# Graph attention layers: the first eight iterations written out instead of three, in another order

### What is the reference?

```python
mask = adj.astype(f32) + eye(n) > 0
for l in range(3):
    si = x @ attn_w[l, :d]
    sj = x @ attn_w[l, d:]
    scores = si[:, :, None] + sj[:, None, :] + attn_b[l]
    scores = where(scores >= 0, scores, 0.2 * scores)
    attn = softmax(where(mask, scores, -inf), axis=-1)
    h = layernorm(x + einsum('bij,bjd->bid', attn, x), g1[l], beta1[l])
    ff = gelu(h @ W1[l] + b1[l], approximate=False) @ W2[l] + b2[l]
    x = layernorm(h + ff, g2[l], beta2[l])
out = layernorm(x_in + x)
```

### What was edited?

Every engine's head is rewritten and now reaches to the end of iteration 7; the loops start at 8. The fixed iterations from 8 on, the tail and all functions are as before. Of the head itself:

- SyncE loads the attention weights first, and the bias columns and W1 of layer 0 ahead of more of x; W1 of layers 1 and 2 follow each other.
- PE calls `columns` first; the products of beta1 with W1 of layer 0 (`shift_through_w1(0)`) stand ahead of the first attention product, and only three calls of `scores` instead of four stand ahead of the first `hidden`.
- DVE does fewer pairs' dot products, masks and row maxima ahead of the first `gl`, and brings them up between the slices of the iterations that follow.
- The waits of POOL on other engines' progress that stood only for order are gone, and its calls are spread over eight iterations.

The core of the diff: SyncE, PE and DVE up to the first slices, and one loop.

```diff
@@ SyncE
+            load_attn()
             load_x(0)
-            load_attn()
             load_adj(0)
+            load_columns()
+            load_adj(1)
             load_x(1)
-            load_adj(1)
+            load_w1(0)
             load_x(2)
-            load_columns()
-            load_w1(0)
             store_mask(0)
...
             load_x(3)
             load_w1(1)
-            load_adj(3)
-            store_mask(1)
+            load_w1(2)
             transpose_p_high(1)
             load_w2(0)
-            load_w1(2)
+            transpose_p_low(1)
             transpose_n_high(0)
+            load_adj(3)
+            transpose_n_low(0)
@@ PE
             pe.wait_ge(s_ident, 1)
+            columns()
             scores(0)
-            columns()
             scores(1)
-            scores(2)
+            shift_through_w1(0)
+            pe.wait_ge(s_b1, 1)
             aggregate(0, 0)
             aggregate(0, 1)
-            pe.wait_ge(s_y, T * 1)
-            shift_through_w1(0)
+            scores(2)
             pe.wait_ge(s_y, T * 1)
             shift_through_w1(1)
-            scores(3)
             pe.wait_ge(s_b1, 1)
             pe.wait_ge(s_y, T * 1)
             shift_through_w1(2)
+            pe.wait_ge(s_b1, 3)
+            aggregate(1, 0)
             pe.wait_ge(s_whi, 1)
             pe.wait_ge(s_w1lo, KD)
             hidden(0, 0)
-            pe.wait_ge(s_b1, 3)
-            aggregate(1, 0)
+            scores(3)
             hidden(0, 1)
             aggregate(1, 1)
             hidden(0, 2)
-            scores(4)
             hidden(0, 3)
...
-            for u in range(3, U):
+            for u in range(8, U):
@@ DVE
             residual(0, 0)
             residual(0, 1)
             layer_norm1_stats(0)
+            row_max(2)
+            denominator(1)
+            row_bias(2)
+            node_dots(3, 1)
+            negative_max(2)
             node_dots(3, 0)
-            row_max(2)
...
+            add_bias(1)
+            add_bias(2)
+            residual(1, 0)
+            make_mask(3)
+            p_low(2)
+            denominator(2)
             row_bias(3)
...
             row_max(3)
-            add_bias(1)
-            negative_max(3)
-            add_bias(2)
-            node_dots(4, 1)
-            denominator(2)
-            make_mask(4)
-            node_dots(4, 0)
-            residual(1, 0)
             gl(0, 0)
```

More of the change, by code:

```diff
@@ L347, in _ @@
             load_w1(1)
-            load_adj(3)
-            store_mask(1)
+            load_w1(2)
             transpose_p_high(1)
             load_w2(0)
-            load_w1(2)
+            transpose_p_low(1)
             transpose_n_high(0)
+            load_adj(3)
+            transpose_n_low(0)
+            load_rows()
+            transpose_p_high(2)
+            load_x(4)
             store_mask(2)
-            transpose_p_low(1)
+            transpose_p_low(2)
+            load_x(5)
             store_mask(3)
-            transpose_n_low(0)
@@ L358, in _ @@
-            load_x(4)
             load_adj(4)
-            load_rows()
-            load_x(5)
-            transpose_p_high(2)
+            transpose_n_high(1)
+            transpose_n_low(1)
+            load_adj(5)
+            load_w2(1)
+            transpose_p_high(3)
             store_mask(4)
-            transpose_p_low(2)
             load_x(6)
-            transpose_n_high(1)
-            load_adj(5)
+            transpose_p_low(3)
+            transpose_n_high(2)
             load_adj(6)
-            transpose_n_low(1)
@@ L370, in _ @@
-            transpose_p_high(3)
-            load_late_rows()
-            transpose_p_low(3)
+            transpose_n_low(2)
             store_mask(5)
[L374 to L378, removed]
             transpose_p_high(4)
             transpose_p_low(4)
+            load_late_rows()
             transpose_n_high(3)
+            load_adj(7)
             transpose_n_low(3)
-            store_mask(6)
@@ L384, in _ @@
-            store_mask(7)
+            load_x(7)
+            load_adj(8)
             transpose_p_high(5)
             load_x(8)
-            load_adj(8)
-            load_w2(2)
-            transpose_p_low(5)
+            transpose_p_low(5)
+            load_adj(9)
+            transpose_n_high(4)
+            store_mask(6)
+            transpose_n_low(4)
+            load_w2(2)
+            transpose_p_high(6)
+            transpose_p_low(6)
+            load_x(9)
+            store_mask(7)
@@ new lines, in _ @@
+            transpose_n_high(5)
+            transpose_n_low(5)
+            store_mask(8)
+            transpose_p_high(7)
+            transpose_p_low(7)
+            load_x(10)
+            transpose_n_high(6)
+            load_x(11)
+            store_mask(9)
+            load_adj(10)
+            transpose_n_low(6)
+            transpose_p_high(8)
+            transpose_p_low(8)
+            transpose_n_high(7)
+            load_x(12)
+            transpose_n_low(7)
+            transpose_p_high(9)
@@ L391, in step @@
+            transpose_p_low(9)
+            store_mask(10)
+            load_adj(11)
+            load_adj(12)
+            load_adj(13)
+            transpose_n_high(8)
+            transpose_n_low(8)
+            transpose_p_high(10)
+            store_mask(11)
+            store_mask(12)
+            transpose_p_low(10)
+            load_x(13)
             def step(u):
@@ L408, in step @@
                     store_out(u - 2)
-            for u in range(3, U + 1):
+            for u in range(8, U + 1):
                 step(u)
@@ L517, in _ @@
             project(0, 2)
+            hidden(0, 6)
             aggregate(2, 0)
-            hidden(0, 6)
+            hidden(0, 7)
+            project(0, 3)
+            scores(4)
+            project(0, 4)
             aggregate(2, 1)
-            project(0, 3)
-            project(0, 4)
-            hidden(0, 7)
             project(0, 5)
@@ L529, in _ @@
             hidden(1, 2)
-            scores(5)
             hidden(1, 3)
             project(1, 0)
-            aggregate(3, 0)
             hidden(1, 4)
-            aggregate(3, 1)
             project(1, 1)
@@ L538, in _ @@
             project(1, 2)
+            aggregate(3, 0)
+            scores(5)
+            aggregate(3, 1)
             hidden(1, 6)
@@ L547, in _ @@
             hidden(2, 2)
+            project(1, 7)
+            hidden(2, 3)
             scores(6)
-            project(1, 7)
-            aggregate(4, 0)
-            hidden(2, 3)
             project(2, 0)
@@ L554, in _ @@
             project(2, 1)
+            aggregate(4, 0)
             hidden(2, 5)
@@ L557, in _ @@
             hidden(2, 6)
+            project(2, 3)
             aggregate(4, 1)
-            project(2, 3)
+            project(2, 4)
             hidden(2, 7)
-            project(2, 4)
+            project(2, 5)
+            hidden(3, 0)
+            project(2, 6)
+            hidden(3, 1)
+            project(2, 7)
+            aggregate(5, 0)
+            hidden(3, 2)
+            aggregate(5, 1)
+            hidden(3, 3)
+            project(3, 0)
+            scores(7)
+            hidden(3, 4)
@@ new lines, in _ @@
+            project(3, 1)
+            hidden(3, 5)
+            project(3, 2)
+            hidden(3, 6)
+            project(3, 3)
+            hidden(3, 7)
+            project(3, 4)
+            hidden(4, 0)
+            project(3, 5)
+            hidden(4, 1)
+            project(3, 6)
+            hidden(4, 2)
+            project(3, 7)
+            hidden(4, 3)
+            scores(8)
+            project(4, 0)
+            hidden(4, 4)
+            project(4, 1)
+            aggregate(6, 0)
@@ new lines, in _ @@
+            hidden(4, 5)
+            project(4, 2)
+            aggregate(6, 1)
+            hidden(4, 6)
+            project(4, 3)
+            hidden(4, 7)
+            project(4, 4)
+            hidden(5, 0)
+            project(4, 5)
+            hidden(5, 1)
+            project(4, 6)
+            hidden(5, 2)
+            project(4, 7)
+            scores(9)
+            hidden(5, 3)
+            project(5, 0)
+            hidden(5, 4)
+            aggregate(7, 0)
+            hidden(5, 5)
@@ new lines, in _ @@
+            aggregate(7, 1)
+            project(5, 1)
+            project(5, 2)
+            hidden(5, 6)
+            project(5, 3)
+            hidden(5, 7)
+            project(5, 4)
+            hidden(6, 0)
+            project(5, 5)
+            hidden(6, 1)
+            project(5, 6)
+            project(5, 7)
+            hidden(6, 2)
+            scores(10)
+            hidden(6, 3)
+            hidden(6, 4)
+            project(6, 0)
+            aggregate(8, 0)
+            project(6, 1)
@@ new lines, in _ @@
+            hidden(6, 5)
+            aggregate(8, 1)
+            project(6, 2)
+            hidden(6, 6)
+            project(6, 3)
+            hidden(6, 7)
+            project(6, 4)
+            hidden(7, 0)
```

(456 more changed lines are left out.)

12 lines of the change are left out of this document (1 added, 11 removed).

### Where does the old version spend its time?

The page is one execution under the profiler, slowest core; times in us unless marked ns, Lnnn a source line. Parts: engine busy times, 40 slices in busy tenths (PEclk is TensorE's granted clock), DMA queues, the critical chain, the costliest instruction groups (busy, mean ns, idle before and its releaser), DMA issues.

```text
span 1218.7 us, 24892 instructions
## 1 busy us (share of the span) xinstructions
PE 1175.4 (96%) x8353; PEld 831.3 (68%) x8353; DVE 1004.8 (82%) x3326; ACT 1020.3 (84%) x1846; POOL 823.3 (68%) x628
## 2 busy tenths in 40 slices
PE   2999999999999999999999999999999999999995
PEld 1867666767676777677676767776777767677663
DVE  7889898988888788878778887888898898887655
ACT  4699878888888888888888888888999999999663
POOL 1466766576666657566665666576878888887876
PEclk9699999999999999999999999999999999999998
DMA  7874643455222222333322223322344354444421
GB/s 250 227 179 102 158 85 87 96 125 93 53 61 53 54 53 61 53 53 60 62 53 53 62 53 53 53 62 56 85 98 94 91 119 96 87 105 96 111 58 66
DMA packets 248748, 107.15 MB, mean 88 GB/s; under 512 B 204936, under 2 KB 240812, under 8 KB 248620
## 3 DMA queue, kind: packets, MB, share of 16 engines
q1 hardware_dynamic: 248620, 105.57, 39.6%
HBM read 42.62 MB, written 12.58 MB: 45 GB/s over the span
## 4 chain that ended last, share of the span: by engine, by line
PE 84%; DVE 1%; POOL 1%; issue 0%; ACT 0%; ACTq 0%; POOLq 0%; DVEq 0%
PE f_bank L467 37%; PE f_bank L455 37%; PE xb L442 9%; PE s_bank L428 1%; POOL stage L1235 0%; POOL x_store L1226 0%; POOL x_store L1230 0%; DVE g_lo L940 0%; DVE stage L1177 0%; DVE x_store L1169 0%; DVE bs L919 0%; DVE x_store L951 0%; DVE x_store L1156 0%; DVE bs L1181 0%; DVE bs L1159 0%
## 5 line engine op out<-in xcount | busy, mean ns | idle before, releaser
L467 PE MATMUL f_bank<-w_hi,g_hi 128*128 128x256 bf16 x1532 | 417.6, 273 | 1.8 <-DVE g_lo L940 1.3
L467 PE MATMUL f_bank<-w_hi,g_lo 128*128 128x256 bf16 x1532 | 417.6, 273 | 0.0
L467 PE MATMUL f_bank<-w_lo,g_hi 128*128 128x256 bf16 x1532 | 417.6, 273 | 0.0
L940 DVE TENSOR_TENSOR g_lo<-f_bank,g_hi 128x512 bf16<-128x512 f32 x384 | 262.4, 684 | 85.9 <-ACT g_hi L663 85.2
L655 ACT ACTIVATE f_bank<-f_bank,cols 128x512 f32<-128x512 f32 x384 | 252.6, 658 | 95.6 <-PE f_bank L455 95.0
L455 PE MATMUL f_bank<-nt_hi,w_hi 128*128 128x512 f16 x768 | 291.7, 380 | 2.5 <-DVE g_lo L940 2.3
L455 PE MATMUL f_bank<-nt_lo,w_hi 128*128 128x512 f16 x768 | 291.6, 380 | 0.0
L455 PE MATMUL f_bank<-nt_hi,w_lo 128*128 128x512 f16 x768 | 291.6, 380 | 0.0
L663 ACT ACTIVATE g_hi<-f_bank 128x512 bf16<-128x512 f32 x384 | 227.3, 593 | 55.9 <-PE f_bank L467 53.0
L1226 POOL TENSOR_TENSOR x_store<-x_store,g_row 128x1024 f32<-128x1024 f32 x47 | 151.0, 3213 | 132.3 <-DVE x_store L951 132.3
L467 PEld LDWEIGHTS f_bank<-w_hi,g_hi 128*128 128x128 bf16 x1532 | 149.8, 98 | 57.6 <-issue 3.1
(11 more groups left out here) (85 smaller groups left out, 2025.3 us busy)
## 6 DMA issues: line engine op xcount, KB each, us to landing
x_store<-in_x SPq DMA_DIRECT2D x16, 512.0 KB, 4.7
stage<-in_adj SPq DMA_DIRECT2D x16, 512.0 KB, 5.4
mask<-mask_store SPq DMA_DIRECT2D x32, 256.0 KB, 2.9
stage<-in_x SPq DMA_DIRECT2D x16, 512.0 KB, 4.0
out<-stage SPq DMA_DIRECT2D x15, 512.0 KB, 3.2
x_store<-in_L_gnn_W SPq DMA_DIRECT2D x6, 1024.0 KB, 8.1
mask_store<-mask SPq DMA_DIRECT2D x16, 256.0 KB, 2.9
pt_hi<-p_hi SPq DMA_TRANSPOSE x48, 3.0
```

The costliest lines, as they stand in the source:

```text
L467: mm = pe.matmul(f2_bank[:, t, :], a[q % 3][:, t * P:(t + 1) * P], b[:, l, c, :], start=(c == 0 and i == 0 and t % 2 == 0), stop=(c == FC ...
L940: dve.tensor_tensor(g_lo[q % 3][:], f1_bank[q % NB1][:], g_hi[q % 3][:], ALU.subtract)\
```

### How fast was the old version?

| | |
|---|---|
| median of 3 runs | 1219.52 us (1219.15 to 1221.13) |
| profiled execution | 1220.39 us, span 1218.7 us |
| PE busy | 1175.4 us (96%) |
| DVE busy | 1004.8 us (82%) |
| ACT busy | 1020.3 us (84%) |
| POOL busy | 823.3 us (68%) |
| mean granted TensorE clock | 0.986 |

### Did it help?

The kernel now needs 0.55% more time.

The change made the kernel slower. The median went from 1219.15 us to 1227.1 us (1224.46 to 1227.34), a ratio of 1.0055 with a 95% interval of 1.0038 to 1.0072. The profiled executions took 1220.39 us before and 1224.46 us after, with spans of 1218.7 and 1222.7 us, so the traces show 4.0 of the 7.95 us; the other four executions of after took 1227.06 to 1227.34 us.

A forecast was written before the change was run, and what follows sets the result against it. PE was taken to bound the kernel once the iterations run, busy all 24.00 us. The head's 4 to 5 us and 3 of 5.2 us lost later made some 7.5 us: 1212 us, 8 times in 10 between 1205 and 1219.

The forecast's parts named there:

- The end moves by as much as PE reaches iteration 8 sooner or later, and nothing else counts: Loop from iteration 8 on: unchanged, so the end shifts only by when PE reaches iteration 8.
- The head ahead of the first products gains 4 to 5 us: PE's head: 6.3 us of products and 1.09 us of scores leave; 4 to 5 us net at the first project.
- Of the 5.2 us that PE lost between 60 and 180 us, 3 come back: PE's losses at 60 to 80 us (1.30) and 140 to 160 us (3.94): spreading the leads regains 3 us.
- the way to the other side: Iterations 3 to 7: irregular orders make gl late, 2.5 us in each of five, 1224 us; slower by over 0.2%: 0.12.
- Spreading the leads over eight iterations fits into DVE's 3 us of slack per 24 us: DVE, over eight iterations: raising later pairs' leads there fits into its slack of 3 us per 24 us.

### Why was the prediction wrong?

The forecast was 1212 us, faster; measured were 1227.1 us against 1219.15 us.

The main cause: at 199 to 206 us, at the end of iteration 5, three long instructions of POOL run one after the other (2.29, 2.52 and 2.40 us) beside DVE's four dot products of pair 10, and three of these take 2.3 to 2.6 us each instead of 0.42. The slice of `gl` behind them is late, PE idles 6.58 us and then runs its next 18 products at 1.2 GHz, which costs another 2.3 us. Putting back a single wait of POOL, the one that the loop has at that place, with DVE's and PE's programs untouched, brought the dot products back to 0.42 us and PE's wait to 0.40 us, and gave 1215.86 us, 0.9974 (0.9963 to 0.9985) of the kernel before.

The Trainium skill has this in "SBUF — State Buffer", section "Who interferes with whom": a VectorE instruction with two SBUF inputs contends with a GpSimd instruction that reads SBUF, and whoever comes second is blocked, not slowed. The traces agree: 0.42 us alone and 2.55 us beside POOL for one dot product, while statistics that read one operand, put in the dot products' place, kept their 0.35 us each beside POOL.

Point by point:

- The end moves by as much as PE reaches iteration 8 sooner or later, and nothing else counts: nearly held. PE reached it 3.14 us later, lost another 0.75 us in iteration 8 itself (24.65 instead of 23.90 us), where a mask of DVE took 4.12 instead of 1.29 us beside POOL, and the span grew by 4.0 us.
- The head ahead of the first products gains 4 to 5 us: the move held and the size was a little large. The first hidden product came 2.06 us earlier and the first project product 3.39 us (60.87 and 57.48 us). Part of the difference is a wait of 2.31 us for the first slices of `gl`, behind a DVE instruction of 128x4 elements that took 2.23 instead of 0.22 us beside POOL. One gain was not in the forecast: between these two products the mean granted clock was 0.75 before and 0.99 after.
- Of the 5.2 us that PE lost between 60 and 180 us, 3 come back: the number came out, and its reason did not hold in full. PE's idle time in all of that stretch fell from 5.8 to 2.6 us. But the 3.94 us of before between 140 and 160 us were put down to DVE still raising the leads. They lie in iterations 3 and 4, where the forecast, in naming the way to the other side, said that PE lost nothing; what they were is shown below. Of the 2.6 us left after, 1.70 stand behind a mask of DVE that took 2.23 instead of 0.43 us beside POOL.
- Spreading the leads over eight iterations fits into DVE's 3 us of slack per 24 us: this step failed. The slack was read from busy times of the settled loop, in which a wait keeps POOL's low half of x behind DVE's dots, mask and bias. The change takes such waits out of the head, all but one (POOL still idles 3.15 us for DVE's low half of p, up to 178.50 us), and as iterations 3 to 7 are now written out, the loop's own wait is missing in them. The forecast gave that no price; it has no term for POOL. DVE's busy time rose by 10.2 us with the same work. What such waits can be worth was measured apart: the kernel before, with the seven order waits of POOL's head taken out and nothing else changed, took 1234.21 us beside 1219.58 us.
- The way to the other side was named as late `gl` in iterations 3 to 7, 2.5 us in each of five. The late `gl` came, but most of it in one place and for another reason: not the irregular order by itself.

The two waits of the third point, and what stood ahead of the second, in the timelines of PE, DVE and POOL of before:

```profile
141.81 0.27 PE L442 MATMUL xb<-x_hi,pt_hi 128*128 128x256 bf16 x1 [2.18 <-DMA pt_lo<-p_lo]
...
155.84 0.39 PE L455 MATMUL f_bank<-nt_hi,w_hi 128*128 128x512 f16 x1 [2.12 <-DVE g_lo L940]
```

```profile
150.01 5.17 DVE L969 SCALAR_TENSOR_TENSOR w_lo<-x_store,cols,w_hi 128x1024 bf16<-128x1024 f32 x1
```

```profile
150.03 4.07 POOL L1263 TENSOR_TENSOR w_lo<-x_store,w_hi 128x2048 bf16<-128x2048 f32 x1
```

One wait is for a transposing DMA. The other stands behind a DVE instruction that took 5.17 us beside POOL, where another of its kind and size, at 130.88 us, took 1.28, so the trace of before already showed the collision. Whether the spreading or SyncE's new order took these waits away, no run separates.

The first three points come to a lead of 6.40 us at iteration 6. With the wait put back, 5.26 us of it are left at iteration 8 (243.91 and 249.17 us) and 4.3 us in the span. It is the place that counts and not the sum: over the first 345 us, DVE's instructions took 8.9 us beyond the median of their kind before (counting those that are over it by more than 0.3 us), 19.8 us after the change, and with the wait put back still 15.2 us, in the fastest of the three kernels.

What stays open: the traces show 4.0 of the 7.95 us between the medians, since the profiled execution of the changed kernel was the fastest of its five, and no trace of another was taken. The run with the one-operand statistics has the changed kernel's orders and shows one way to lose more: PE's wait in iteration 5 was 1.98 us long instead of 1.70, the granted clock then stood at 0.50 from 177.40 to 180.60 us instead of 1.00, and iteration 6 began 1.98 us later, ahead of the replaced dot products. That the other four executions (mean granted clock 0.986, and 0.987 in the profiled one) lost time in this way would fit, and is not shown.

### What carries over to other kernels?

A wait that no data need may still be worth having: where an engine off the critical path is held back, look at what runs on its neighbour in that time before taking the wait out. When two engines can block each other, leads and slack are counted in stretches free of the other engine's long instructions, not in busy time, which counts blocked time as work. In a trace, compare single durations of one kind of instruction: 0.42 beside 2.55 us for the same shape finds at once what the busy share hides. Here the trace of the kernel before would have told: 5.17 beside 1.28 us.
